# Macaron block (half FFN, attention, half FFN), fp32 in fp16 parts: the first FFN chunk reordered with the QKV weight's steps moved, and attention's dense projection done in fp16 parts inside attention's last two groups

### Which function is being tuned?

```python
def _binary_diff_weight(w, base):
    d = w - base
    return base + jnp.mean(jnp.abs(d)) * jnp.sign(d)

def ffn(x, w1, m1, w2, m2, w3, m3):            # W1, W2, W3 = _binary_diff_weight(w, m)
    return (silu(x @ W1.T) * (x @ W3.T)) @ W2.T

def attn(x, w_qkv, b_qkv, w_dense, b_dense):   # 32 query heads, 8 KV heads, head size 16, causal
    q, k, v = split(x @ w_qkv.T + b_qkv); q, k = rope(q), rope(k)
    ctx = softmax(mask(q @ k.T / 16)) @ v
    return ctx @ w_dense.T + b_dense

# x: 2 x 1024 x 512 fp32; inner size of the FFN 1792
x = x + 0.5 * ffn(layernorm(x), ...)
x = x + attn(layernorm(x), ...)
x = x + 0.5 * ffn(layernorm(x), ...)
```

### What does the change do?

Four things change. (1) In the first FFN chunk VectorE's and ScalarE's instructions come in another order, fine-grained between the three weights; the third weight's differences go from GpSimd to VectorE; the second weight's signs get a buffer of their own, so they no longer wait until the first weight's signs have been used; LayerNorm 1 is computed before the last down tiles, and its four transposes go to four PSUM banks before the last down tile. A Newton step of every LayerNorm takes three instructions instead of four. (2) The QKV weight's bound, units and low part, and the bias rows, which stood ahead of the last two tiles of chunks 1 and 2, are placed behind the products of those tiles. (3) The dense projection uses fp16 parts: ScalarE scales the dense weight and makes its high part and GpSimd its low part in the first two rounds of attention, and a tile takes twelve fp16 matmuls in place of four fp32 ones. (4) Tiles 0 to 7 (batch 0) are transposed and projected between the scores and values of rounds 16 and 17; their high and low parts, their adds and LayerNorm 8 are done by VectorE there. Tiles 8 to 15 follow behind, with ScalarE making the high parts. The bias is added to x by GpSimd during rounds 2 to 9.

```diff
     ctx_sb = at("ctx_sb", [P, 512], F32, B0 + 32768)
-    wd = at("wd", [P, HB, HID], F32, R0)
+    wd_raw = at("wd_raw", [P, HB, HID], F32, R0)
+    wd_at = [at(f"wd_at{i}", [P, 2, HID], F16, a) for i, a in enumerate((D0 + 6144, D0 + 14336, B0 + 30720, C0 + 6144))]
+    wd = [at(f"wd_{n}", [P, HB, HID], F16, R0 + 4096 * i) for i, n in enumerate(("hi", "lo"))]
     bd = at("bd", [P, HID], F32, R0 + 8192)
-    ctx_t = [at(f"ctx_t{i}", [P, HB, P], F32, R0 + 10240 + i * 2048) for i in range(2)]
+    ctx_t = [[at(f"ctx_t{n}{i}", [P, HB, P], F16, R0 + 10240 + i * 2048 + j * 1024) for j, n in enumerate(("hi", "lo"))]
...
             return t.rearrange("p (a b) -> p a b", a=HB)[:, :, 2 * P * p:2 * P * (p + 1)]
         return t.rearrange("p (a b) -> p a b", a=IT)[:, 2 * p:2 * p + 2, :]
+
+    def sign_of(w):
+        return wsign_up if w == 1 else wsign
+
+    def ln_bank(n, j):
+        return (LNT, LNT + 1, GATE, UP)[j] if n == 1 else LNT + j % 2
     def half(w, j, p):
...
@@ -385,6 +401,11 @@
                 sp.dma_start(qa[g % BUF][at_row:at_row + 1, :, :].rearrange("r j (t q) -> r (j t) q", q=P),
                              mrow[2 * SEQ_TILES * n:2 * SEQ_TILES * (n + 1), :])\
                     .then_inc(m_placed, 16)
+            if g == 7:
+                sp.wait_ge(wdlo_ready, HB)
+                for i in range(2):
+                    for n in range(2):
...
@@ -427,27 +448,13 @@
                                     channel_multiplier=1).then_inc(consts_ready, 1)
         pool.wait_ge(consts_ready, 6)
-        def down_difference(p):
-            _, slot, first, n, cols = WEIGHTS[2]
-            pool.wait_ge(m_loaded[first + p], 16)
-            pool.wait_ge(w_loaded[first + p], 16)
...
             pool.wait_ge(part_ready, w + 1)
             nc.gpsimd.partition_all_reduce(allr[:, w, 0:1], part[:, w, 0:1], P, RADD).then_inc(allr_ready, 1)
...
-        over_partitions(0)
-        for p in range(4):
-            down_difference(p)
-        over_partitions(1)
-        for p in range(4, 7):
-            down_difference(p)
-        over_partitions(2)
-        over_partitions(3)
+        for w in range(4):
+            over_partitions(w)
         H2 = HEAD // 2
...
+        def dense_low(n):
+
+            pool.wait_ge(wdhi_ready, n // 2 + 1)
+            nc.gpsimd.tensor_tensor(out=wd_at[2 + n // 2][:, n % 2, :], in0=wd_raw[:, n, :], in1=wd_at[n // 2][:, n % 2, :],
+                                    op=ALU.subtract).then_inc(wdlo_ready, 1)
+
+        def dense_bound():
+
+            pool.wait_ge(part_ready, 5)
+            nc.gpsimd.partition_all_reduce(allr[:, 3, 1:2], part[:, 3, 1:2], P, RMAX).then_inc(allr_ready, 1)
+
+        def bias_x(i):
+
+            nc.gpsimd.tensor_tensor(out=x[:, i, :], in0=x[:, i, :], in1=bd[:, :], op=ALU.add).then_inc(bias_ready, 1)
+
         for k in range(GROUPS + 2):
             mask_unit(k - 2, 7)
...
-            if w:
-                act.wait_ge(weff_ready, SLICES * w)
-            nc.scalar.activation(wsign[:, p * cols:(p + 1) * cols], w_raw[:, w, p * cols:(p + 1) * cols],
+            act.wait_ge(diff_ready, first + p + 1)
+            if w == 1:
+                act.wait_ge(lnt_full, TPC)
+            if w == 2:
+                act.wait_ge(weff_ready, SLICES)
+            nc.scalar.activation(sign_of(w)[:, p * cols:(p + 1) * cols], w_raw[:, w, p * cols:(p + 1) * cols],
                                  ACT.Sign).then_inc(sign_ready, 1)
         def split_hi(w, p):
...
-            if p == 0:
-                for j in range(TPC):
-                    ln_hi(0, j)
+        magnitude(0, 0)
+        sign(0, 0)
+        magnitude(0, 1)
+        ln_hi(0, 0)
+        ln_hi(0, 1)
+        sign(0, 1)
+        magnitude(0, 2)
+        magnitude(0, 3)
+        sign(0, 2)
+        sign(0, 3)
+        ln_hi(0, 2)
+        ln_hi(0, 3)
+        sign(1, 0)
+        magnitude(1, 0)
         split_hi(0, 0)
-        magnitude(1, 0)
         split_hi(0, 1)
         split_hi(0, 2)
         first_silu(0)
         split_hi(0, 3)
         magnitude(1, 1)
+        sign(1, 1)
         first_silu(1)
+        first_silu(2)
         split_hi(0, 4)
-        first_silu(2)
+        sign(1, 2)
+        first_silu(3)
+        first_silu(4)
+        magnitude(1, 2)
+        first_silu(5)
         split_hi(0, 5)
...
+        def dense_magnitude():
+
+            act.wait_ge(wd_loaded, 32)
+            nc.scalar.activation(probs[0][:, :, :].rearrange("p h q -> p (h q)"),
+                                 wd_raw[:, :, :].rearrange("p t n -> p (t n)"), ACT.Abs,
+                                 accum_out=part[:, 3, 1:2]).then_inc(part_ready, 1)
+
+        def dense_high():
+
+            act.wait_ge(wd_scaled, 1)
+            act.wait_ge(part_ready, 5)
+            nc.scalar.activation(wd_raw[:, :, :].rearrange("p t n -> p (t n)"),
+                                 wd_raw[:, :, :].rearrange("p t n -> p (t n)"), ACT.Copy, scale=wc[:, 3, 3:4])\
+                .then_inc(wd_unit, 1)
+            act.wait_ge(wd_unit, 1)
+            for n in range(2):
+                nc.scalar.copy(wd_at[n][:, :, :], wd_raw[:, 2 * n:2 * n + 2, :]).then_inc(wdhi_ready, 1)
+
         act.reg_load(score_unit, es[0:1, 0:1].bitcast(I32))
...
+        def context_high(i):
             act.wait_ge(dt_full, i + 1)
-            if i >= 2:
-                act.wait_ge(dense_full, i - 1)
-            nc.scalar.copy(ctx_t[i % 2][:, :, :].rearrange("p a b -> p (a b)"), ps[:, 4 + i % 2, :])\
-                .then_inc(ctx_t_ready, 1)
-
-        for i in range(TOKEN_TILES):
-            take_ctx_t(i)
-            if i in (12, 13):
-                ln_hi(8, 2 * (i - 12))
-                ln_hi(8, 2 * (i - 12) + 1)
+            act.wait_ge(dense_full, i - 1)
+            nc.scalar.copy(ctx_t[i % 2][0][:, :, :].rearrange("p a b -> p (a b)"), ps[:, rows_bank(i), :])\
+                .then_inc(ctx_hi_ready, 1)
+
+        for i in range(SEQ_TILES, TOKEN_TILES):
+            context_high(i)
...
+            var, y, a, b = (nw[:, i, :] for i in range(4))
             for _ in range(3):
                 chain(nc.vector.tensor_tensor(out=a, in0=y, in1=y, op=ALU.mult))
-                chain(nc.vector.tensor_tensor(out=b, in0=a, in1=var, op=ALU.mult))
-                chain(nc.vector.tensor_scalar(a, b, -0.5, 1.5, ALU.mult, ALU.add))
-                chain(nc.vector.tensor_tensor(out=y, in0=y, in1=a, op=ALU.mult))
-            chain(nc.vector.tensor_scalar(rstd[:, m, :], y, XS, None, ALU.mult))
+                chain(nc.vector.scalar_tensor_tensor(out=b, in0=a, scalar=-0.5, in1=var, op0=ALU.mult, op1=ALU.mult))
+                chain(nc.vector.scalar_tensor_tensor(out=y, in0=b, scalar=1.5, in1=y, op0=ALU.add, op1=ALU.mult))
+            chain(nc.vector.tensor_scalar(rstd[:, n % 4, :], y, XS, None, ALU.mult))
+
...
@@ -898,66 +1004,133 @@
                                     in1=first_split(t, 0).rearrange("p (a b) -> p a b", a=2),
                                     op=ALU.subtract).then_inc(hlo_ready, 1)
-        layer_norm(0)
+        x_tiles_ready(dve, 0)
+        for j in range(TPC):
+            norm_rows(0, j)
+        base_max(0, 0)
         difference(0, 0)
-        base_max(0, 0)
+        norm_seed(0)
+        norm_newton(0)
         difference(0, 1)
-        for j in range(TPC):
-            ln_lo(0, j)
...
         difference(0, 3)
         base_max(0, 3)
+        ln_lo(0, 0)
+        ln_lo(0, 1)
         weight_parts(0)
+        difference(1, 0)
         weight_stats(0)
-
         chain(nc.vector.tensor_scalar(scal[:, 0:1], wc[:, 0, 4:5], 1.0 / XS, None, ALU.mult))
         chain(nc.vector.tensor_scalar(scal[:, 1:2], wc[:, 0, 3:4], 1.0 / (XS * H_BOUND), None, ALU.mult))
         assert steps[0] == SCAL_READY, steps[0]
+        ln_lo(0, 2)
+        ln_lo(0, 3)
         effective(0, 0)
-        for p in range(SLICES):
-            if p + 1 < SLICES:
-                effective(0, p + 1)
-            split_lo(0, p)
-            if p % 2 == 0:
-                difference(1, p // 2)
-            else:
-                base_max(1, p // 2)
+        effective(0, 1)
+        effective(0, 2)
+        split_lo(0, 0)
+        difference(1, 1)
...
-            if p + 1 < SLICES:
-                effective(1, p + 1)
-            if p >= 5:
-                first_lo(p - 5)
-            split_lo(1, p)
-            if p >= 4:
...
+        first_product(5)
+        difference(2, 6)
+        base_max(2, 3)
+        first_product(6)
+        first_product(7)
+        split_lo(1, 5)
+        base_max(2, 4)
+        base_max(2, 5)
+        base_max(2, 6)
+        first_product(8)
         weight_parts(2)
...
+        split_lo(2, 5)
+        first_lo(11)
+        x_tiles_ready(dve, 1)
+        for j in range(TPC):
+            norm_rows(1, j)
+        first_lo(12)
+        split_lo(2, 6)
+        norm_seed(1)
+        norm_newton(1)
+        normalised(1)
+        first_lo(13)
         for j in range(TPC):
             ln_lo(1, j)
...
+        def qkv_bounds():
+
```

(320 more changed lines are left out.)

243 lines of the change are left out of this document (154 added, 89 removed).

### What does the profiler show before the change?

The page is one execution under the profiler, slowest core; times in us unless marked ns, Lnnn a source line. Parts: engine busy times, 40 slices in busy tenths (PEclk is TensorE's granted clock), DMA queues, the critical chain, the costliest instruction groups (busy, mean ns, idle before and its releaser), DMA issues.

```text
span 1590.7 us, 25041 instructions
## 1 busy us (share of the span) xinstructions
PE 1474.8 (93%) x9584; PEld 659.8 (41%) x9584; DVE 873.8 (55%) x1375; ACT 643.4 (40%) x903; POOL 149.9 (9%) x217
## 2 busy tenths in 40 slices
PE   0788999899999987799999999989999999999998
PEld 0233444344444443334343444324444444444443
DVE  7979432432544476899999999923431422412212
ACT  4464111121122254388888888781211112112111
POOL 0320000000000143012121212210000000000000
PEclk9989999999999998599999999999999999999999
DMA  9501800000000001000000000024000000000000
GB/s 389 195 0 53 354 0 0 1 0 0 1 0 1 1 1 34 1 2 2 2 2 3 2 3 2 2 102 177 0 0 0 28 0 0 27 0 1 27 0 27
DMA packets 16459, 57.38 MB, mean 36 GB/s; under 512 B 4848, under 2 KB 4848, under 8 KB 15856
## 3 DMA queue, kind: packets, MB, share of 16 engines
q1 hardware_dynamic: 16368, 56.11, 9.1%
HBM read 40.63 MB, written 15.20 MB: 35 GB/s over the span
## 4 chain that ended last, share of the span: by engine, by line
PE 83%; DVE 9%; ACT 3%; issue 3%; DMA 0%; POOL 0%; DVEq 0%; ACTq 0%; POOLq 0%
PE ps L1232 32%; PE ps L1253 16%; PE ps L1491 9%; PE ps L1406 7%; PE ps L1472 5%; PE ps L1393 3%; PE ps L1589 3%; PE ps L1279 2%; PE ps L1226 1%; DVE rowmax L1120 1%; PE ps L1501 1%; DVE wbase L877 1%; ACT probs L706 1%; PE ps L1365 1%; DVE w_raw L842 1%
## 5 line engine op out<-in xcount | busy, mean ns | idle before, releaser
L1232 PE MATMUL ps<-xt_hi,w_all 128*128 128x512 f16 x896 | 283.3, 388 | 42.3 <-DVE w_all L883 19.7
L706 ACT ACTIVATE probs<-ps 128x1024 f32<-128x1024 f32 (+3 forms) x384 | 294.1, 814 | 48.5 <-PE ps L1472 45.5
L1120 DVE TENSOR_REDUCE rowmax<-ps 128x2 f32<-128x1024 f32 (+3 forms) x208 | 237.1, 1140 | 15.7 <-PE ps L1414 7.4
L971 DVE SCALAR_TENSOR_TENSOR hb<-ps,scal,silub 128x512 f32<-128x512 f32 x56 | 42.0, 751 | 266.6 <-PE ps L1232 266.6
L1406 PE MATMUL ps<-ka,qa 48*128 48x512 f16 (+3 forms) x768 | 165.7, 345 | 15.4 <-DVE rowmax L1120 9.2
L1232 PE MATMUL ps<-xt_lo,w_all 128*128 128x512 f16 x448 | 173.9, 388 | 0.0
L1491 PE MATMUL ps<-probs,vs 128*32 128x512 f32 (+3 forms) x1536 | 164.4, 500 | 1.4 <-ACT ctx_sb L725 0.8
L1232 PEld LDWEIGHTS ps<-xt_hi,w_all 128*128 128x128 f16 (+1 forms) x896 | 89.4, 100 | 155.9 <-issue 46.0
L1124 DVE TENSOR_REDUCE rowmax<-ps 128x1 f32<-128x512 f32 x192 | 131.2, 684 | 16.3 <-PE ps L1406 13.5
L1472 PE MATMUL ps<-qa,ka 50*128 50x512 f16 (+3 forms) x768 | 133.3, 330 | 3.7 <-ACT probs L706 3.0
L1253 PE MATMUL ps<-w32b_all,hhib 128*128 (+1 forms) x448 | 133.3, 379 | 0.0
(11 more groups left out here) (154 smaller groups left out, 2160.8 us busy)
## 6 DMA issues: line engine op xcount, KB each, us to landing
spill<-w_all SPq DMA_DIRECT2D x1, 10752.0 KB, 28.8
w32b_all<-spill SPq DMA_DIRECT2D x1, 7168.0 KB, 20.9
x<-x_in SPq DMA_DIRECT2D x4, 1024.0 KB, 5.3
y_out<-x SPq DMA_DIRECT2D x4, 1024.0 KB, 4.2
wbase<-m1t SPq DMA_DIRECT2D x4, 896.0 KB, 12.7
w_raw<-w1t SPq DMA_DIRECT2D x4, 896.0 KB, 14.2
wbase<-m3t SPq DMA_DIRECT2D x4, 896.0 KB, 24.3
w_raw<-w3t SPq DMA_DIRECT2D x4, 896.0 KB, 24.3
```

Source lines behind the costliest of these rows:

```text
L706: nc.scalar.activation(probs[u % PBUF][:, 2 * pair:2 * pair + 2, 0:q1 - q0], wide(("scores", g, (u, pair)))[:, :, 0:q1 - q0], ACT.Exp, sca ...
L971: nc.vector.scalar_tensor_tensor(out=bufs["h"][u][:, :], in0=ps[:, UP, :], scalar=scal[:, 1:2], in1=bufs["silu"][u][:, :], op0=ALU.mult, o ...
L1120: nc.vector.tensor_reduce(dst, src, AX.X, ALU.max).then_inc(pair_taken, 1)
L1232: last = mm(ps[:, bank, :], w[a][:, k, bass.ts(t, P)], xt[b][:, k, :], start=(k == 0 and n == 0), stop=(k == HB - 1 and n == 2))
```

### What were the times without the change?

| | |
|---|---|
| median of 3 runs | 1590.66 us (1590.39 to 1592.07) |
| the profiled execution | 1592.39 us, span 1590.7 us |
| TensorE busy | 1474.8 us (93%) |
| VectorE busy | 873.8 us (55%) |
| ScalarE busy | 643.4 us (40%) |
| GpSimd busy | 149.9 us (9%) |
| mean granted TensorE clock | 0.973 of full speed |

### What did the forecast say?

The prediction took the change to act where TensorE waits for others or runs slow fp32 passes, in three stretches. Its sum was 1590.7 - 24 - 7 - 22 + 2 = 1540 us, range 1522 to 1561 us.

### Faster or slower?

Faster: a run takes 4.0% less time than it did.

The kernel after takes 1527.8 us (1527.18 to 1528.74, 4 runs) against 1590.99 us before (1590.39 to 1592.07): ratio 0.9603, 95% interval 0.9586 to 0.9619. That is 63 us less; 51 us were forecast. The time lies in the range given.

The account below looks back on a forecast made before the run.

Parts of the forecast that it names:

- First chunk: First FFN chunk: 36 us of TensorE idle or slow, held by VectorE's in-order weight work; about 24 us should come back.
- ScalarE's late signs of the second weight: First FFN chunk: VectorE is held by ScalarE's signs of the second weight, which come only at 77.72 us and later.
- the seven differences that VectorE takes over from GpSimd: First FFN chunk: seven differences added to VectorE's work, the reason given for not expecting all 36 us.
- QKV weight: Before the LayerNorm transposes: TensorE's wait stands behind the weight's bound steps; moving them should give about 7 us.
- one wait of 6.5 us: TensorE's wait before the LayerNorm transposes, behind the QKV weight's bound steps; the only wait the prediction named there.
- Dense: Dense projection up to the second FFN, 68.7 us: fp16 parts and eight tiles inside attention should save 22 us net.
- the last rounds: Attention's rounds bound by ScalarE: tiles 0 to 7 add 24 us of TensorE, partly hidden; rounds grow by 19 us.
- the stretch behind attention: Dense start to second FFN, 68.7 us: tiles 8 to 15 and LayerNorm's transposes would then take 27 us.
- the tile: One dense tile in fp16 parts: twelve matmuls take 2.6 us, with transposes 3.1 us, against 4.3 us with LayerNorm 8.
- Attention's steady rounds: Attention with bias and dense-weight work added on GpSimd and ScalarE: may lose 2 us.
- The strongest way to a slower kernel: GpSimd's passes slow VectorE's reductions, VectorE waits for ScalarE in the first chunk: about 1600 us; slower by over 0.2% 0.04.

### Why was the prediction right, and where its sizes were off?

The forecast was 1540 us, 51 us less, and the kernel took 1527.8 us, 63 us less. The main cause of the outcome is the first FFN chunk: its second chunk starts 31.7 us earlier (186.29 to 154.61 us), half of all that was gained. There the kernel before let TensorE wait 22.5 us in the middle of the chunk; the kernel after lets it wait 0.5 us. The finer order of VectorE's and ScalarE's instructions brought most of it, 20 to 24 us by comparison of kernels with and without it; the rest came with the second weight's early signs and with GpSimd's subtractions moved to VectorE.

*First chunk, forecast 24 us, measured 31.7.* That TensorE was held by in-order work on the weights was right. Two steps below it were not.

- The prediction took ScalarE's late signs of the second weight for what held VectorE. They did, for 4.1 us, but with the early signs alone, put into the kernel before, the time fell by only 3.4 us (to 1587.48 us) and the second chunk started 4.3 us earlier. TensorE waited mainly for the SiLU of the gate tiles, 16.5 us in all, and still 13.3 us with the early signs. ScalarE's timeline before shows how: a magnitude that waited 6.24 us for VectorE's difference stood ahead of a SiLU, and the SiLU, the thing TensorE needed to get a PSUM bank back, waited behind it. That difference was itself stretched, to 4.17 us, by GpSimd's subtraction beside it; in the old order with early signs and without GpSimd's work TensorE still waited 10.0 us for the SiLU.
- The prediction held the seven differences that VectorE takes over from GpSimd for a cost, and cut the gain from 36 to 24 us for it. They were a gain. While GpSimd subtracted, VectorE's instructions stretched from 1.27 to 3.37 us and from 2.01 to 4.17 us. A difference takes VectorE 1.21 us, 8.5 us for seven; with them put back on GpSimd in the kernel after, VectorE was stretched by about 11.5 us in all (2.75 + 2.10 + 2.16 + 4.2 + 0.3 by its timeline), 3.0 us more than it was spared, and the second chunk started 3.4 us later (the kernel took 1531.86 us). In the kernel before, with early signs, moving them to VectorE brought the second chunk 7.4 us forward.

So the 24 us were not worked out from what brought the gain: that they came near 31.7 owes something to luck.

Early signs and transfer together, in the kernel before with its coarse order, gave 10.7 us (1580.6 against 1591.26 us; second chunk at 174.58 us). The other 20 us of the 31.7 came only with the rest of the reordering: slices of three weights taken in turn, with which TensorE waits no longer for a SiLU, a product or a low part, and the LayerNorm transposes ahead of the last down tile (about 2 of the 20 us, the gap ahead of the second chunk). The clock is inside these numbers: before, the granted clock from 80 to 120 us was 0.83, after it was 1.00; by the remainder about 7.7 us of the 31.7 are that. Which single step of the order is worth how much was not tried.

*QKV weight, forecast 7 us, measured 11.8.* The mechanism was right: VectorE did these steps while TensorE stood before the LayerNorm transposes. The term was mis-sized. It counted one wait of 6.5 us where the row of TensorE's waits gave 8.8 us in two waits, and it left out what follows a wait. Behind the first, with the granted clock at 0.50, eight transposes took 1.94 us in place of 0.87, and the twelve matmuls that followed 4.04 in place of 2.59; behind the second, with the granted clock at 1.00, the transposes took 1.23 us, 0.4 more, and the matmuls no longer than usual. 8.8 + 2.5 + 0.4 = 11.7 us. With the steps at the old place in the kernel after, the time rose by 11.4 us (to 1539.2 us).

*Dense, forecast 22 us, measured 20.7.* Both halves were close: the last rounds grew by 19.1 us (forecast 19), and the stretch behind attention fell by 39.7 us (forecast 41.7). The term that was somewhat mis-sized is the tile. It was put at 3.1 us; in the chain of the kernel that had all sixteen tiles in fp16 parts behind attention it took 3.44 us, since transposes wait for an add two tiles back. An fp32 tile had taken 3.87 us, so that wait takes back half of the 0.84 us that the fp16 matmuls save. The kernel with all tiles behind attention took 1536.94 us, 9.1 us more than the kernel after (7.9 us between the same points of the traces), so putting eight tiles into the last rounds was worth 8 to 9 us, although it made the rounds 19.1 us longer. Eight tiles are 8 x 3.03 = 24.2 us of TensorE's instructions, so 5.1 us of them fitted into holes (from 1030 to 1070 us TensorE had been busy 34.37 of 40 us), and 8 x 0.41 = 3.3 us of waiting for adds went: 8.4 us together. Most of that work was moved, not hidden. The other 12.8 us of the 20.7 came with fp16 parts and LayerNorm 8 off the chain, which were not run apart; LayerNorm 8 was about 10 us of the chain before (1110.10 to 1120.09 us).

*Attention's steady rounds, forecast 2 us more, measured 1.7 us.* The size was right, the place was not: a round takes 25.6 us before and after, and the 1.7 us lie in the first rounds, in which ScalarE and GpSimd work on the dense weight; which step costs them was not tried. The strongest way to a slower kernel, GpSimd's sixteen passes over x slowing the row maxima, did not come: a reduction of 512 columns took a mean of 683 ns before and after, one of 1024 columns 1223 ns before and after, while each GpSimd pass took 1273 ns. The Trainium skill ("SBUF — State Buffer", the section on the two separate sides) says that VectorE and GpSimd contend for a shared port pair only where VectorE's instruction has two SBUF inputs or runs in a two-port mode. The traces agree on both sides: the two-input instructions took 3.37 and 4.17 us beside GpSimd's subtractions, while the reductions from PSUM did not change, nor did a maximum over one SBUF tile (2.01 us beside a subtraction and without one).

### What carries over to other kernels?

Where TensorE waits for an engine, read what that engine had ahead of the needed instruction, in its own timeline: in this kernel the cause was an instruction in the queue that itself waited, and an order that serves the consumer's next need first was worth more (20 to 24 us) than earlier signs and GpSimd's work taken over (11.7 us together). When a wait of TensorE goes, look for what the clock lost behind it; in this kernel that was 2.5 us behind a wait of 6.5 us, by the remainder about 7.7 us with the 22.5 us of waits in the first chunk, and nothing behind a wait of 2.3 us, where only the transposes started 0.4 us slower. An elementwise step with two SBUF inputs, moved from GpSimd to VectorE, can be more than free where the two ran such steps at the same time.

### What did the runs show that was not expected?

- The clock fell with single waits, but not with every one. After a wait of 6.5 us at 280.5 us, TensorE's next transposes and about the first seven matmuls ran at half speed (0.43 us apart in place of 0.216), then at full speed; the granted clock was 0.50 from 285 to 290 us. After a wait of 3.8 us that ended at 62.35 us the first three matmuls were at full speed and the next ones, from about 63 to 66.3 us, 0.43 us apart (granted clock 0.53 from 63 to 65 us): here it fell only after the work had begun again. After a wait of 2.3 us at 400.1 us the granted clock was 1.00 and the matmuls 0.216 us apart; eight transposes took 1.23 in place of 0.87 us there, which the granted clock does not explain (behind a wait of 1.0 us at 1129.98 us eight took 1.23 us too, at a granted clock of 1.00). For the longer waits the Trainium skill ("TensorE: Matmul & The Clock Gate", on the oscillation of the gate in real kernels) tells of the same: idle gaps inside a kernel bring the low level back, and the work behind them starts slow.
- The granted clock of a window is not the whole of it: in the kernel after it reads 1.00 from 41 to 46 us, where the first ten matmuls of the chunk stood 0.43 us apart. Both kernels have this start.
- A GpSimd subtraction of two fp32 operands of 1024 columns took 3.0 us beside VectorE's work (mean of seven, kernel before); on VectorE the same step takes 1.21 us.
